# Two transformer layers with expert layers on one core: the second layer starts later, beside expert tiles in halves

## The chip, the cores and the metric

One Trainium2 chip, one of its cores. The metric is the device time of one execution in microseconds, the median of several runs; lower is better.

## The reference

Sixteen batches of 112 rows of 256 pass through four blocks, each added to its input under a gate. All arithmetic is in float32.

```python
x = x + tanh(g_xattn[0]) * attention0(layernorm(x), ctx)   # 16 heads of 16, 375 keys, full softmax
x = x + tanh(g_ffn[0])   * experts0(layernorm(x))          # 8 experts 256 -> 1024 -> 256, the best 2 of each row
x = x + tanh(g_xattn[1]) * attention1(layernorm(x), ctx)   # softmax over the 32 largest scores of a row only
x = x + tanh(g_ffn[1])   * experts1(layernorm(x))          # 16 experts of 64, the best 4, computed for all and masked
```

The first two lines are called the first layer here (layer 0 in the code), the last two the second layer (layer 1).

## The kernel before

**Slots and steps.** A layer takes a batch in 14 slots; a slot is one tile of 128 query-head rows against 375 keys. Two slots make a pair: an even slot issues both score tiles (L635) and opens on DVE with their maxima: one reduction over the pair for the first layer (L1104), two 8-wide maxima for the second (L1107, L1108). POOL negates them (L966), ACT takes the exponentials in the odd slot (L820, L823), and only then is the score bank free for the next pair. The first layer is then scaled by its sum on POOL (weigh, L974). The second layer looks for the 32 largest on DVE: rounds of match-and-replace and 8-wide maxima (select, L1110), rounds 0 and 1 in the even slot and 2 and 3 in the odd one, two or three slots after the maxima; POOL then subtracts what is left and scales (keep, L983). Five slots after the scores PE transposes the weights (L644). The other work of a batch (projections K0, K1, Q0, Q1, V01, V2, the weighted sums PV0 and PV1, the output O, the norms LN1 and LN2, the gate GATE and RANK, the second expert layer KEYS, SEL, PICK, HWT, VAL) is tied to slots by PLAN (L72).

A step is at most one slot of each layer, some stages of expert tiles, and one event. The five engines all walk the same list of steps (program(), L233), each issuing its own part in order. All stages that need a matmul bank share two banks in turn.

**Experts of the first layer.** Batches form groups of 6, 6 and 4. When the first layer has done a group, BASE0 and BASE count and place its rows on DVE, three PUT events scatter them to DRAM from POOL (indirect DMAs, L1029), and ROWS lets SP load the first sorted tiles. There are 18, 18 and 14 tiles of 128 rows. A tile is R (two transposes, L769), U0 and U1 (32 matmuls, L779, relu on ACT, L913), and D (16 matmuls, L786); SP loads the weights of tile t+2 when U1 and D of tile t are done. After the last tile three GET events gather the results on POOL (L1039), and ADD adds them on DVE (12 or 8 instructions, L1246), waiting for all of them together. A batch of the second layer may only go on when the ADD of its group is issued (due_now, L226).

**The planner.** The list follows from two tables of costs, TENSOR (PE) and VECTOR (DVE), in tenths of a microsecond. Where the second layer is due, it always goes; the first layer's slots and a tile (UNIT = 76) join when the summed PE cost is under the summed DVE cost plus BIAS = 30. Where it isn't due, the first layer goes alone with one unit in each step. A unit is D of one tile, U of the next and R of the one after. The first layer may run ahead of an unreturned group by one group's attention and 8 slots (free, L214). While the first layer is alone, its pairs alternate between both layers' score banks (WIDE, banks_of).

Walked through, the planner gives this order (388 steps, numbered from 0; a slot is written (batch, slot)):

| steps | first layer | second layer | expert tiles and events |
|---|---|---|---|
| 0-108 | up to (7,4) | | group 0: BASE0 103, BASE 104, PUT 105-107, ROWS 108 |
| 109-131 | (7,5)-(8,13) | | tiles 0-17, a unit in each step, D17 in 128; GET 128-130, ADD 131 |
| 132-192 | (9,0)-(13,4) | preparation, (0,0)-(3,13) | slots five apart; group 1: BASE0 187 to ROWS 192 |
| 193-203 | (13,5)-(14,1) | (4,0)-(4,10) | tiles 18-28, a unit in each step |
| 204-214 | four slots | (4,11)-(5,7) | three units |
| 215-224 | (14,7)-(15,2) | none | the last six tiles of group 1; GET 221-223, ADD 224 |
| 225-249 | (15,3)-(16,13) | (5,8)-(7,4) | BASE0 of group 2 at 249 |
| 250-263 | | (7,5)-(8,4) | BASE to ROWS 254; a unit in each step from 255 |
| 264-293 | | (8,5)-(10,6) | a unit in every third or fourth step; GET 290-292, ADD 293 |
| 294-387 | | (10,7)-(17,2) | |

## Time and profile before

| | us |
|---|---|
| median of 3 runs | 1881.14 (1880.64 to 1886.14) |
| the profiled execution | 1889.67 |
| its span in the trace | 1887.8 |
| PE busy | 1456.8 |
| DVE busy | 1201.2 |
| POOL busy | 899.3 |
| ACT busy | 883.1 |

Busy time is the time in which an engine had an instruction running; matmuls are pipelined and their ends modelled, so PE's figure is not PE at its peak. The granted clock is TensorE's, as a share of 2.4 GHz, mean over a stretch; it has two levels, 1.2 and 2.4 GHz. Of an idle stretch the trace names what ended it.

### The profile page before, as it was taken

Reading aid. Unit: us, or ns where it says so; the run is one execution under the profiler, and the core shown is the slowest. Engines: PE = TensorE matmul, PEld = TensorE weight load, DVE = VectorE, ACT = ScalarE, POOL = GpSimd, SP = SyncE. Lnnn points to the kernel's source line nnn. Section 1 sums busy time; section 2 is a strip of 40 time slices with the busy share of each in tenths; the row PEclk is TensorE's granted clock in tenths of the full one; section 3 lists DMA queues with packets and bytes.
Section 4 is the critical chain, followed back from the end, with each engine's and each line's share of the span. In section 5 each row is a group of like instructions: output and inputs, shape, how many; then the busy total and the mean of one; then the engine's idle time right before and its main releaser. Section 6 shows DMA issues by size and latency. Waiting matters only on the chain.

```text
span 1887.8 us, 30704 instructions
## 1 busy us (share of the span) xinstructions
PE 1456.8 (77%) x9750; PEld 1059.2 (56%) x9750; DVE 1201.2 (64%) x3809; ACT 883.1 (47%) x2662; POOL 899.3 (48%) x1320
## 2 busy tenths in 40 slices
PE   5888859996777887779989667769888566757665
PEld 3655548885454555468768545448676344434443
DVE  2333411012698988854472099984778799999994
ACT  4767624543665555445554344434444244334431
POOL 4657552123575656553343455453344544444443
PEclk9989869997887978789989877779998777787787
DMA  5000048872000000336636200047632100000000
GB/s 204 15 12 18 10 166 266 272 264 64 9 12 15 12 9 11 114 99 236 216 100 207 92 1 12 3 156 230 206 122 77 33 3 9 11 11 3 9 3 5
DMA packets 56931, 156.60 MB, mean 83 GB/s; under 512 B 14946, under 2 KB 36052, under 8 KB 43604
## 3 DMA queue, kind: packets, MB, share of 16 engines
q1 hardware_dynamic: 53700, 147.30, 23.6%
q0 software_dynamic: 3072, 7.34, 1.2%
q8 instruction: 80, 1.31, 0.3%
q14 instruction: 79, 0.65, 0.1%
HBM read 140.20 MB, written 14.42 MB: 82 GB/s over the span
## 4 chain that ended last, share of the span: by engine, by line
DVE 35%; PE 34%; POOL 12%; issue 9%; ACT 4%; POOLq 3%; DVEq 3%; DMA 1%; ACTq 0%
DVE rest L1126 15%; PE mb L779 10%; DVE tops L1134 9%; PE mb L786 9%; POOL etile L971 4%; PE sc L635 4%; PE tb L644 2%; PE mb L740 2%; POOL rden L978 2%; DVE tops L1107 2%; PE mb L688 2%; DVE tops L1108 2%; ACT hT L913 2%; PE mb L658 1%; POOLq L979 1%
## 5 line engine op out<-in xcount | busy, mean ns | idle before, releaser
L971 POOL TENSOR_TENSOR etile<-etile,rden 128x375 f32<-128x375 f32 x448 | 354.7, 813 | 44.3 <-issue 14.7
L1126 DVE MATCH_REPLACE8 rest<-tops,rest 128x375 f32<-128x375 f32 x672 | 354.7, 533 | 0.2 <-issue 0.2
L988 POOL TENSOR_TENSOR etile<-etile,rest 128x375 f32<-128x375 f32 x224 | 215.1, 981 | 277.0 <-DVE rest L1126 273.0
L644 PE MATMUL tb<-ident,etile 128*125 128x128 f32 x1344 | 270.5, 329 | 95.6 <-POOL etile L971 93.3
L644 PEld LDWEIGHTS tb<-ident,etile 128*125 128x125 f32 x1344 | 212.0, 220 | 225.0 <-issue 207.2
L1134 DVE MAX8 tops<-rest 128x8 f32<-128x375 f32 x672 | 332.9, 537 | 0.0
L1104 DVE TENSOR_REDUCE top<-sc 128x2 f32<-128x750 f32 x112 | 104.7, 935 | 348.6 <-PE sc L635 348.2
L843 ACT ACTIVATE pT<-tb 125x384 f32<-125x384 f32 x448 | 212.9, 499 | 139.3 <-PE tb L644 138.2
L823 ACT ACTIVATE etile<-sc,negm 128x375 f32<-128x375 f32 x224 | 129.3, 577 | 193.4 <-POOL negm L966 193.3
L786 PE MATMUL mb<-w,hT 128*128 128x256 f32 x800 | 186.8, 388 | 9.2 <-ACT qt L892 2.8
L779 PEld LDWEIGHTS mb<-xT,w 128*128 128x128 f32 x1600 | 186.3, 192 | 4.7 <-DVE out_row L1233 0.8
L779 PE MATMUL mb<-xT,w 128*128 128x128 f32 x1600 | 187.0, 276 | 1.3 <-ACT kT L863 0.5
L635 PE MATMUL sc<-kT,qs 32*128 32x375 f32 x512 | 142.4, 637 | 46.5 <-ACT etile L823 37.8
L820 ACT ACTIVATE etile<-sc,negm 128x375 f32<-128x375 f32 x224 | 127.6, 585 | 92.1 <-POOL negm L966 91.9
L786 PEld LDWEIGHTS mb<-w,hT 128*128 128x128 f32 x800 | 151.7, 194 | 32.7 <-ACT qt L892 3.3
L913 ACT ACTIVATE hT<-mb,b 128x128 f32<-128x128 f32 x400 | 114.0, 368 | 103.7 <-PE mb L779 103.7
L966 POOL TENSOR_SCALAR negm<-top 128x2 f32<-128x2 f32 x112 | 25.3, 226 | 277.9 <-DVE top L1104 276.9
L635 PE MATMUL sc<-kT,qt 64*128 64x375 f32 (+1 forms) x384 | 123.6, 587 | 34.4 <-ACT etile L823 25.6
L688 PE MATMUL mb<-ctxT,wk 128*128 128x375 f32 x256 | 122.5, 613 | 20.1 <-DVE X L1178 16.9
L1107 DVE MAX8 tops<-sc 128x8 f32<-128x375 f32 x112 | 61.0, 545 | 106.4 <-PE sc L635 105.5
L694 PE MATMUL mb<-wv,ctxT 128*125 128x256 f32 x384 | 101.9, 404 | 29.0 <-DVE X L1178 24.1
L1006 POOL TENSOR_TENSOR yrow<-yrow,b 128x256 f32<-128x256 f32 x50 | 36.4, 728 | 182.4 <-ACT yrow L919 182.3
(167 smaller groups left out, 2219.4 us busy)
## 6 DMA issues: line engine op xcount, KB each, us to landing
w<-in_w SPq DMA_DIRECT2D x100, 1024.0 KB, 5.0
ctxT<-in_ctxT SPq DMA_DIRECT2D x32, 375.0 KB, 3.0
b<-in_b SPq DMA_DIRECT2D x50, 128.0 KB, 4.3
xrow<-tile_rows SPq DMA_DIRECT2D x50, 128.0 KB, 4.4
tile_out<-yrow SPq DMA_DIRECT2D x50, 128.0 KB, 5.0
tile_rows<-w SPq DMA_DIRECT2D x3, 768.0 KB, 12.9
out_x<-out_row SPq DMA_DIRECT2D x16, 112.0 KB, 1.9
X<-in_x SPq DMA_DIRECT2D x1, 1680.0 KB, 10.3
```

Of the source, the lines that this page charges most:

```text
L635: pe.matmul(sc[banks_of(layer, serial(step, layer))[0]][:, i, 0:KEYS], who, kT[layer][rows, c, :], start=True, stop=True)\
L644: mm = pe.transpose(tb[k][0:KCH, t * P:(t + 1) * P], etile[layer][g % RING][:, t * KCH:(t + 1) * KCH], ident[:])
L688: mm = pe.matmul(m[:, 0:KEYS], w[layer, "k"][:, c, oc * P:(oc + 1) * P], ctxT[layer][:, c, :], start=(c == 0), stop=(c == DC - 1))
L779: mm = pe.matmul(m[:, i * TILE:(i + 1) * TILE], w1[arg % 2][:, c, at:at + P], xT[:, c, :], start=(c == 0), stop=(c == DC - 1))
L786: mm = pe.matmul(m[:, 0:D], hT[:, i, :], w2[arg % 2][:, i, :], start=(i == 0), stop=(i == FT - 1))
L823: act.activation(e[:], src[:, s % 2, 0:KEYS], ACT.Exp, bias=bias_s, scale=SCALE)\
L843: act.activation(dst, src, ACT.Copy).then_inc(t_copied[k], 1)
L913: a = act.activation(hT[:, j, :], m[:, i * TILE:(i + 1) * TILE], ACT.Relu, bias=b1t[arg % 2][:, j:j + 1])
L971: pool.tensor_tensor(e[:], e[:], rden[layer][:, s:s + 1].broadcast_to([P, KEYS]), ALU.mult)\
L988: pool.tensor_tensor(e[:], e[:], rest[(g + i) % RESTS][:], ALU.subtract)
L1126: ins = dve.match_replace(z[:], top[:, 8 * r:8 * r + 8], z[:] if r else e[:], 0.0)
L1134: linked(dve.max(tops[:, s + i, 8 * r + 8:8 * r + 16], rest[(g + i) % RESTS][:]))
```

## The change

Expert tiles are issued in half units: one has U0 and U1 of a tile and R of the next, the other has D; UNIT is 38 each. Where the second layer isn't due, a step takes two halves (DENSE). Where it is due, the planner now gives both steps of a pair their halves first and lets the first layer join afterwards, if PE's sum is still under DVE's plus 30; a lead of one sum over the other is kept up to 300 units (FORGET). The second layer's preparation is held back until the first layer has passed slot (12,0) (HOLD). BASE comes a step later, six steps without an event follow ROWS, the rows are put, gathered and added in three parts by batches, each part with its own landing semaphore, and a second-layer batch may go on when the first part of the ADD is issued. The normalised rows xn have separate tiles for the attention's norm (Q) and the experts' norm (F).

The new order, 427 steps from 0 on:

| steps | first layer | second layer | expert tiles and events |
|---|---|---|---|
| 0-111 | up to (7,7) | | group 0: BASE0 103, BASE 105, PUT 106-108, ROWS 109 |
| 112-115 | none | | none |
| 116-134 | (7,8)-(8,12) | | tiles 0-17, two halves in each step, D17 in 134 |
| 135-139 | (8,13)-(9,3) | | GET 134-136, ADD 137, 138, 139 |
| 140-178 | (9,4)-(12,0) | | |
| 179-199 | (12,1)-(13,7) | preparation, (0,0)-(1,1) | slots six apart; group 1: BASE0 191 to ROWS 197 |
| 200-203 | none | (1,2)-(1,5) | |
| 204-215 | (13,8)-(14,5) | (1,6)-(2,3) | R18, then a half in each step, to U of tile 23 |
| 216-261 | none | (2,4)-(5,7) | 25 halves, D of 23 to D of 35; six of the 23 pairs hold two; GET 260, 261 |
| 262-263 | (14,6), (14,7) | none | GET 262, ADD 263 |
| 264-297 | (14,8)-(16,13) | (5,8)-(7,13) | the same slot of both; ADD 264, 265; BASE0 of group 2 at 297 |
| 298-309 | | (8,0)-(8,11) | BASE 299, PUT 300-302, ROWS 303 |
| 310-330 | | (8,12)-(10,4) | R36, then a half in each step, to D of tile 45 |
| 331-349 | | (10,5)-(11,9) | 8 halves, two pairs hold two; GET 344-346, ADD 347-349 |
| 350-426 | | (11,10)-(17,2) | |

The diff, cut to its core:

```diff
+REST_B, REST_R, REST_A = 1, 6, 0
 
 TENSOR = {"Q1": 7, "Q0": 7, "K0": 14, "K1": 14, "V01": 20, "V2": 10, "PV0": 14, "PV1": 14, "O": 10, "XN": 4, "XQ": 4,
           "GATE": 5, "RANK": 11, "KEYS0": 19, "KEYS1": 19, "SEL": 4, "HWT0": 6, "HWT1": 6, "VAL": 37}
 VECTOR = {"O": 4, "LN1Q": 9, "LN2Q": 4, "LN1F": 9, "LN2F": 4, "PICK": 15, "VAL": 5, "GATE": 10, "GATE2": 8, "RANK": 3}
-UNIT = 76
-BIAS, EXTRA = 30, 9999
+UNIT, DENSE = 38, 2
+BIAS, BIAS0, FORGET = 30, 30, 300
+HOLD = 12, 0
...
-    for i in range(len(tiles) + 2):
-        unit = []
-        if i >= 2:
-            unit.append(("D", tiles[i - 2]))
-        if 1 <= i <= len(tiles):
-            unit += [("U0", tiles[i - 1]), ("U1", tiles[i - 1])]
-        if i < len(tiles):
-            unit.append(("R", tiles[i]))
-        yield unit
+    yield [("R", tiles[0])]
+    for i, t in enumerate(tiles):
+        yield [("U0", t), ("U1", t)] + [("R", s) for s in tiles[i + 1:i + 2]]
+        yield [("D", t)]
+
+
+def part_of(g, part):
+
+    first = [FIRST[g] + SIZES[g] * i // PUTS for i in range(PUTS + 1)]
+    return range(first[part], first[part + 1])
...
-            self.waiting = [("BASE0", self.g), ("BASE", self.g)] + [("PUT", (self.g, i)) for i in range(PUTS)] \
-                + [("ROWS", self.g)]
+            self.waiting = [("BASE0", self.g)] + [None] * REST_B + [("BASE", self.g)] + [("PUT", (self.g, i)) for i in range(PUTS)] \
+                + [("ROWS", self.g)] + [None] * REST_R
             self.stage = "dispatch"
         if self.stage == "experts" and not self.units:
-            self.waiting = [("GET", (self.g, i)) for i in range(PUTS)] + [("ADD", self.g)]
+            self.waiting = [("GET", (self.g, i)) for i in range(PUTS)] + [None] * REST_A \
+                + [("ADD", (self.g, i)) for i in range(PUTS)]
             self.stage = "return"
         if not self.waiting:
             return []
         event = self.waiting.pop(0)
+        if event and event[0] == "ADD" and event[1][1] == 0:
+            self.done = self.g
         if not self.waiting:
             if self.stage == "dispatch":
                 self.units, self.stage = list(expert_units(self.g)), "experts"
             else:
-                self.done, self.g, self.stage = self.g, self.g + 1, "attend"
-        return [event]
+                self.g, self.stage = self.g + 1, "attend"
+        return [event] if event else []
...
+        if due and one[0][0] < 0 and back.slots and back.slots[0] <= HOLD:
+            due = False
         mine = [one.pop(0) for _ in range(min(count, len(one)))] if due else [None] * count
         if not due:
             tensor = vector = 0
-        beside = None
+            for first in mine:
+                zero = back.slot()
+                unit = [stage for _ in range(DENSE) for stage in back.unit()]
+                yield Step(None, zero, unit, back.events())
+            continue
+        for first in mine:
+            tensor, vector = tensor + Step(first).tensor(1), vector + Step(first).vector(1)
+        more = 0
+        while more < min(len(mine), len(back.units)) and tensor < vector + BIAS:
+            more, tensor = more + 1, tensor + UNIT
+        beside = count == 1 or tensor < vector + BIAS0
         for i, first in enumerate(mine):
-            work = Step(first)
-            if due:
-                tensor, vector = tensor + work.tensor(1), vector + work.vector(1)
-            if i == 0:
-                beside = not due or count == 1 or tensor < vector + BIAS
             zero = back.slot() if beside else None
-            work = Step(None, zero)
-            if due and zero:
+            if zero:
+                work = Step(None, zero)
                 tensor, vector = tensor + work.tensor(0), vector + work.vector(0)
-            unit = []
-            if not due or tensor < vector + BIAS:
-                unit = back.unit()
-                tensor += UNIT if due and unit else 0
-            yield Step(first, zero, unit, back.events())
-        while due and tensor + EXTRA < vector and back.free() and not back.units:
-            for _ in range(2):
-                zero = back.slot()
-                work = Step(None, zero)
-                if zero:
-                    tensor, vector = tensor + work.tensor(0), vector + work.vector(0)
-                yield Step(None, zero, (), back.events())
+            if i >= more and back.units and tensor < vector + BIAS:
+                more, tensor = i + 1, tensor + UNIT
+            yield Step(first, zero, back.unit() if i < more else (), back.events())
+        tensor, vector = max(tensor, vector - FORGET), max(vector, tensor - FORGET)
...
-                    for i in range(SIZES[g] * TOP)[part::PUTS]:
-                        at = FIRST[g] * TOP + i
-                        pool.indirect_dma_start(io["tile_rows"],
-                                                bass.IndirectOffsetOnAxis(ap=row_of[:, at:at + 1], axis=0),
-                                                kept[:, i // TOP, :], None).then_inc(x_scattered, 16)
+                    for b in part_of(g, part):
+                        for at in (b * TOP, b * TOP + 1):
+                            pool.indirect_dma_start(io["tile_rows"],
+                                                    bass.IndirectOffsetOnAxis(ap=row_of[:, at:at + 1], axis=0),
+                                                    kept[:, b - FIRST[g], :], None).then_inc(x_scattered, 16)
                 if stage == "GET":
                     g, part = arg
                     if part == 0:
                         for k in both:
                             pool.wait_ge(y_stored[k], 16 * ((START[g + 1] + 1 - k) // 2))
-                    for i in range(SIZES[g] * TOP)[part::PUTS]:
-                        at = FIRST[g] * TOP + i
-                        pool.indirect_dma_start(mix[i], None, io["tile_out"],
-                                                bass.IndirectOffsetOnAxis(ap=row_of[:, at:at + 1], axis=0))\
-                            .then_inc(mix_landed, 16)
+                    for b in part_of(g, part):
+                        for at in (b * TOP, b * TOP + 1):
+                            pool.indirect_dma_start(mix[at - FIRST[g] * TOP], None, io["tile_out"],
+                                                    bass.IndirectOffsetOnAxis(ap=row_of[:, at:at + 1], axis=0))\
+                                .then_inc(mix_landed[part], 16)
...
-                if kind[1] == "Q" and (kind[0], "XN") in turns.at:
-                    wait_turn(dve, (kind[0], "XN"), m_filled, turns)
-                    wait_turn(dve, (kind[0], "XN"), m_evacuated, turns)
-                if kind[1] == "F" and (kind[0], "XQ") in turns.at:
-                    wait_turn(dve, (kind[0], "XQ"), m_filled, turns)
+
+                used = (kind[0], "XQ" if kind[1] == "Q" else "XN")
+                if used in turns.at:
+                    wait_turn(dve, used, m_filled, turns)
+                    if kind == (0, "F"):
+                        wait_turn(dve, used, m_evacuated, turns)
                 dve.wait_ge(rstd_ready, normed[kind])
-                dve.tensor_scalar(xn[kind[0]][:], src, mv[kind][:, 0:1], rstd[kind][:], ALU.subtract, ALU.mult)\
-                    .then_inc(xn_ready, 1)
+                dve.tensor_scalar(xn[kind][:], src, mv[kind][:, 0:1], rstd[kind][:], ALU.subtract, ALU.mult)\
+                    .then_inc(xn_ready[kind], 1)
...
-                    dve.wait_ge(mix_landed, due(mix_landed, 16 * SIZES[arg] * TOP))
+                    g, part = arg
+                    mine = part_of(g, part)
+                    dve.wait_ge(mix_landed[part], due(mix_landed[part], 16 * len(mine) * TOP))
                     for j in range(TOP):
-                        for i in range(SIZES[arg]):
-                            b = FIRST[arg] + i
+                        for b in mine:
                             at = b * TOP + j
-                            dve.scalar_tensor_tensor(X[:, b, :], mix[i * TOP + j], w_of[:, at:at + 1], X[:, b, :],
-                                                     ALU.mult, ALU.add)
+                            dve.scalar_tensor_tensor(X[:, b, :], mix[at - FIRST[g] * TOP], w_of[:, at:at + 1],
+                                                     X[:, b, :], ALU.mult, ALU.add)
                         dve.drain()
-                    dve.drain().then_inc(mix_added, 1)
+                    if part == PUTS - 1:
+                        dve.drain().then_inc(mix_added, 1)
```

## Rows read from the trace of the kernel before

**Rows 1.** The page: engines' busy time and share, then shares of the ending chain.
```profile
PE 1456.8 (77%) x9750; PEld 1059.2 (56%) x9750; DVE 1201.2 (64%) x3809; ACT 883.1 (47%) x2662; POOL 899.3 (48%) x1320
...
DVE 35%; PE 34%; POOL 12%; issue 9%; ACT 4%; POOLq 3%; DVEq 3%; DMA 1%; ACTq 0%
```

**Rows 2.** The page's 40 slices of the span: DVE, busy tenths.
```profile
DVE  2333411012698988854472099984778799999994
```

**Rows 3.** Windows (from:to, length, engines' busy us, clock, DMA): plain steps.
```profile
core 0: us, PE busy (x) PEld busy (x) DVE busy (x) ACT busy (x) POOL busy (x), PEclk, DMA share, GB/s
168.60:199.80 31.20, 27.32 (x215) 18.18 (x216) 11.22 (x30) 21.24 (x67) 19.64 (x33) 0.89 0.04 13
553.80:717.50 163.70, 130.12 (x896) 85.83 (x896) 146.46 (x461) 91.56 (x272) 98.53 (x148) 0.83 0.04 11
1092.50:1219.10 126.60, 91.82 (x631) 62.74 (x631) 117.83 (x387) 59.40 (x169) 66.87 (x95) 0.78 0.02 6
1534.80:1597.80 63.00, 41.84 (x238) 26.91 (x238) 61.05 (x202) 25.11 (x70) 29.98 (x42) 0.77 0.03 9
1579.00:1887.80 308.80, 203.28 (x1153) 129.26 (x1151) 273.46 (x907) 112.44 (x305) 137.71 (x185) 0.76 0.02 7
```

**Rows 4.** Windows, columns as in rows 3: a whole tile in each step.
```profile
268.70:437.00 168.30, 160.00 (x1137) 142.13 (x1136) 14.57 (x36) 78.77 (x263) 37.81 (x60) 1.00 0.74 243
809.80:937.20 127.40, 118.65 (x847) 99.60 (x848) 58.86 (x178) 63.70 (x207) 50.38 (x75) 0.97 0.56 188
1268.60:1330.60 62.00, 57.52 (x415) 50.63 (x416) 26.65 (x90) 29.43 (x96) 17.98 (x23) 1.00 0.72 237
```

**Rows 5.** Windows, columns as in rows 3: a whole tile now and then.
```profile
952.60:968.90 16.30, 15.48 (x81) 12.23 (x82) 9.59 (x30) 7.59 (x23) 7.44 (x12) 0.84 0.44 143
977.80:993.20 15.40, 15.40 (x132) 13.18 (x131) 9.87 (x30) 6.98 (x21) 8.51 (x13) 0.98 0.48 163
1342.50:1468.00 125.50, 108.56 (x700) 83.72 (x699) 106.12 (x350) 62.13 (x185) 53.52 (x74) 0.92 0.32 105
1403.60:1416.80 13.20, 12.53 (x110) 11.06 (x111) 8.23 (x26) 5.59 (x17) 4.40 (x6) 0.87 0.43 160
```

**Rows 6.** Timeline (start, us, engine, line) of steps 281 and 282, a whole tile.
```profile
1426.48 4.81 PE L786 MATMUL mb<-w,hT 128*128 128x256 f32 x16
...
1434.90 1.14 ACT L913 ACTIVATE hT<-mb,b 128x128 f32<-128x128 f32 x4 [0.65 <-PE mb L779]
...
1436.18 0.60 ACT L823 ACTIVATE etile<-sc,negm 128x375 f32<-128x375 f32 x1
...
1438.45 0.56 DVE L1107 MAX8 tops<-sc 128x8 f32<-128x375 f32 x1 [2.97 <-PE sc L635]
```

**Rows 7.** Windows, columns as in rows 3: preparation, dispatches and returns.
```profile
437.00:470.70 33.70, 21.10 (x129) 13.82 (x129) 8.70 (x30) 9.59 (x30) 17.18 (x21) 0.73 0.15 46
470.70:553.80 83.10, 59.92 (x423) 39.33 (x424) 67.12 (x202) 49.26 (x149) 50.20 (x80) 0.79 0.04 10
769.80:787.00 17.20, 14.59 (x52) 8.53 (x52) 15.20 (x61) 8.27 (x23) 7.93 (x14) 0.60 0.39 128
1011.50:1092.50 81.00, 61.03 (x405) 50.21 (x405) 13.55 (x33) 31.23 (x101) 29.70 (x39) 0.86 0.45 148
1219.10:1254.40 35.30, 19.39 (x104) 12.66 (x105) 31.67 (x114) 8.08 (x23) 18.46 (x24) 0.65 0.47 162
1476.90:1506.80 29.90, 11.42 (x75) 7.77 (x64) 20.65 (x64) 5.71 (x17) 16.60 (x21) 0.72 0.16 49
```

**Rows 8.** Timeline of the return of group 0.
```profile
437.57 3.70 PE L786 MATMUL mb<-w,hT 128*128 128x256 f32 x16
...
445.32 1.07 POOL L1039 DMA_INDIRECT w<-tile_out,row_of  x1 [2.83 <-issue]
...
462.76 0.94 POOL L1039 DMA_INDIRECT w<-tile_out,row_of  x1 [0.30 <-issue]
...
465.45 5.00 DVE L1246 SCALAR_TENSOR_TENSOR X<-w,w_of,X 112x256 f32<-112x256 f32 x12 [17.00 <-DMA w<-tile_out,row_of]
```

More of the change, by code:

```diff
@@ L368, in build @@
         vz = [sb(f"vz{l}", [KCH, KC, PAIRS, 3 * DK]) for l in both]
-        xn = [sb(f"xn{l}", [SEQ, D]) for l in both]
+        xn = {(l, k): sb(f"xn{l}{k}", [SEQ, D]) for l in both for k in "QF"}
         xqT = [sb(f"xqT{l}", [P, DC, SEQ]) for l in both]
@@ L461, in build @@
         rstd_ready = sem("rstd_ready")
-        xn_ready = sem("xn_ready")
+        xn_ready = {(l, k): sem(f"xn_ready{l}{k}") for l in both for k in "QF"}
         ldiff_ready = sem("ldiff_ready")
@@ L481, in build @@
         y_stored = [sem(f"y_stored{k}") for k in both]
-        mix_landed = sem("mix_landed")
+        mix_landed = [sem(f"mix_landed{i}") for i in range(PUTS)]
         mix_added = sem("mix_added")
@@ L880, in run @@
                             act.wait_ge(x_scattered, 16 * TOP * FIRST[g])
-                        act.activation(kept[:, i, :], xn[0][:], ACT.Copy)
+                        act.activation(kept[:, i, :], xn[0, "F"][:], ACT.Copy)
                     act.activation(xnT[layer][:].rearrange("p c q -> p (c q)"), m[:, 0:DC * SEQ], ACT.Copy)\
```

5 lines of the change are left out of this document (3 added, 2 removed).

## The prediction, made before the change was run

> **What bounds the kernel now.** I read the page's busy shares and its chain first [rows 1]: no engine is full (PE 77%, DVE 64%), and the chain that ended last is split almost evenly between DVE (35%) and PE (34%). A chain split like that means stages with different limits, one after the other, so the shares say nothing on the change. The slices of the page [rows 2] show it: DVE is at 0 to 4 tenths in the first ten slices, at 2 and 0 in slices 22 and 23, and at 9 only where the second layer runs. The second layer is what fills DVE. So I cut the trace into windows of whole steps (every even step opens with DVE's maxima, L1104 for the first layer, L1107 for the second; the window edges are the starts of those instructions) and read each stage's price per step.
>
> Plain steps [rows 3]: the first layer alone takes 31.2 us for 14 steps, 2.23 a step, and no engine is full. The second layer alone takes 63.0 for 14, 4.5 a step, with DVE busy 61.05 of the 63.0: this is DVE's own time. Both layers side by side take 163.7 for 28, 5.85 a step, DVE 146.5 of it.
>
> Steps with a whole expert tile each [rows 4]: 168.3/18 = 9.35 with the first layer, 62.0/6 = 10.33 with the second, 127.4/11 = 11.58 with both, PE busy 93 to 95% at a granted clock of 0.97 to 1.00. These are PE's. By differences: a second-layer step costs PE 11.58 - 9.35 = 2.23, a first-layer step 11.58 - 10.33 = 1.25, a tile 8.10, a half of one 4.05.
>
> So DVE bounds second-layer steps at 4.5, and a tile fits beside two of them only if PE's 8.1 + 2 x 2.23 = 12.6 stays under 9.0; it doesn't, but one half does (8.5). Where a whole tile stands in one step now and then, 24 steps took 125.5 instead of 24 x 4.5 = 108, so 2.9 a tile [rows 5]. Why it costs anything at that rate is in rows 6: D takes 4.81, U and R follow in the same step, ACT's relu of U (L913) stands ahead of its exponentials of the scores (L823) in its order, PE's next scores wait for those, and DVE sits 2.97 us at L1107 until they are there.
>
> The last piece are the seams [rows 7, 8]: the return of group 0 costs 33.7 us for four steps; and 81.0 us in which the second layer has no step at all (DVE busy 13.55), because its batch 6 needs group 1, whose last six tiles come beside the first layer only.
>
> **The change part by part.** The orders stand in the tables above; I sum the new one stage by stage on the profiled execution's own time.
>
> (1) Up to the last tile of group 0. BASE, PUT and ROWS come one step later, and tiles start at step 116 instead of 109. PE's queue then holds the wait for the rows behind two more slots of the first layer, which go on during it; but POOL scatters the rows behind two more negations and weighings, so the rows come some 2 us later. 18 steps with a tile each stay 18 at 9.35. D17 starts 1 us later (0 to +3) than in the trace: 438.
>
> (2) Return of group 0. In the trace the first gather is issued 7.8 us after D17 starts, gathers come 0.94 + 0.30 = 1.24 apart, the last ends 1.8 ahead of the landing, and the twelve adds (5.00) stand together behind it at 465.45 [rows 8]. In three parts, two thirds of the adds run before it, and the last 1.7 after it: 31 us instead of 33.7 (26 to 34), at 469, with the first layer at slot (9,4), not (9,0). That is 8.9 us of its work that fits in.
>
> (3) First layer alone, 39 steps: 39 x 2.23 = 87, at 556. They have both score banks, as the slots of the row have (WIDE). In the trace they ran beside the second layer for 5.85 - 4.5 = 1.35 each; this part of the change costs 39 x 0.88 = 34 us.
>
> (4) Preparation and both layers, steps 179 to 199: the trace's same 5 + 14 steps took 83.1 [rows 7]; two more at 5.85; BASE0 and BASE add 17.2 - 11.7 = 5.5 [rows 7]. 100, at 656. The layers are now six slots apart instead of five, so both open their pairs in the same step. Nothing in the trace shows that; it is bounded by DVE's busy time, 146.5/28 = 5.23, and by 1 us a step above the row; I take 5.85.
>
> (5) Four steps of the second layer alone, in which the rows of group 1 are on their way: 18, at 674.
>
> (6) Steps 204 to 215, both layers and a half tile each: PE needs 2 x 4.05 + 2 x 3.48 = 15.1 a pair; the trace has two pairs with both layers and one tile, 16.3 and 15.4 [rows 5]. Six at 16, less 3.5 because the first holds R18 only: 92.5 (87 to 105), at 767.
>
> (7) Steps 216 to 261, second layer with 25 halves: DVE 46 x 4.5 = 207. Six of the 23 pairs hold two halves; I charge these 2.9 each and the others nothing: 224.5, at 991. Ends: 207, and all 12.5 tiles at 2.9, 243.
>
> (8) Return of group 1: D35, then two second-layer steps, two of the first layer, and adds in steps 263 to 265. From D35's start, by the intervals of rows 8: first gather 7.8, four gathers 5.0, landing 1.8, adds 1.7: 16; POOL has the next gathers ahead of the first layer's negation, so both layers' scores come some 8 later; DVE has about 6 of its own work. 20 us at the seam (12 to 26) and 3.4 for the other adds: at 1015. It replaces the 81.0 of rows 7.
>
> (9) Both layers, 34 steps, of which 14 have only the first layer's last batch to finish. The row of 126.6 for 24 steps [rows 3], less ten at 5.85, gives 4.86 for such a step: 20 x 5.85 + 14 x 4.86 = 185, at 1200. The offset is now 0; same bounds as in (4).
>
> (10) 12 second-layer steps, 54, and the dispatch of group 2, 35.3 - 5.85 - 5 x 4.5 = 6.9 [rows 7]: at 1261.
>
> (11) R36, then ten pairs with two halves each (the planner's lead of up to 300 units lets them in densely): 4.5 + 10 x 12.6, at 1391.5. PE sets this; the dearest pair of the trace with one tile took 13.2 [rows 5].
>
> (12) Steps 331 to 349: 19 x 4.5, two pairs with two halves 5.8, and the return of group 2 as it is now, 29.9 - 18 = 11.9 [rows 7]: 103, at 1495.
>
> (13) From slot (11,10) on, 77 steps of the second layer alone are in both: 308.8 [rows 3]. End: 1804, against 1887.8.
>
> The split of xn takes away DVE's wait for PE's transposes; it lies under the terms above and I cost it at nothing (a gain of 1 at most per batch). SP's order moves with the steps: loads for tile t+2 still go out one half after U1 or D; at 12.6 us a tile they have more room than at 9.35.
>
> So the 84 us come from this: the second layer starts 85 later, but its run shortens from 1417 to 1248: 32 of the 50 tiles now stand beside it, in halves, where 26 did, whole, and the 81 us without it are gone.
>
> **The rivals.** (a) Halves cost as much as wholes. If the 2.9 comes from ACT's order and not from the sum of PE's work, each U pays it: (7) goes to 243, (11) to 13.2 a pair, (12) by 6: 18.5 + 6 + 6 = 30, so 1828. For it: rows 6, where U's relu is the step before the exponentials. Against: without D ahead of it U ends some 4 us sooner, and DVE's stall there was 3.
>
> (b) The clock. Spread halves leave PE gaps where whole tiles kept it at 1.00 [rows 4]; beside second-layer steps the granted clock is 0.77 [rows 3]. A D took 4.81 in such a stretch [rows 6] and 3.70 in the dense one [rows 8]: 1.1 a half. Where PE sets the pace there are 48 halves (12 + 20 + 16 in pairs of two), so +53: 1851. Against: the sparse whole tiles were granted 0.92 [rows 5].
> The Trainium skill, page "TensorE: Matmul & The Clock Gate", section "Loop structure matters more than you think", says to keep matmuls back to back, as waits between bursts send the clock down. The granted clocks of rows 3 and 4 agree with it.
>
> (c) Slower: the two layers in step. With offsets 6 and 0 the PE waits for both layers' score banks ahead of the first score matmul (in scores(), L612 on), so the slower layer's exponentials hold both. If ACT's work of a pair then stood in line with DVE's, a pair would take (146.5 + 91.6)/14 = 17.0 [rows 3] and not 11.7; on the 24 pairs in which both have scores, +127: 1925. It decides from 3.5 a pair on (84/24). Against: DVE has four matches and four maxima to run between, so ACT's work has cover.
>
> (d) It doesn't do what it says: the halves wait for weights or rows, so that the second layer stalls as in the 81.0 window. The dense windows move 188 to 243 GB/s beside the same loads and PE stays over 90% busy there [rows 4], so I give it little; half of the gain lost is 1840.
>
> **How the numbers follow.** The span of 1804 is 1.9 short of the execution's time (1889.67 for 1887.8), and the median of the runs shown is 8.5 below that: 1804 + 1.9 - 8.2 = 1798. Chances: forecast 0.66, (a) 0.13, (b) 0.10, (c) 0.06, (d) 0.05. The low end takes both-layer steps at DVE's 5.23 (-23), (7) at 207 (-17): 1758; the high end holds (a) and (b): 1855. A measurement of this kernel tells 0.3% (6 us) from no change. Slower is (c) but for its mildest part, 0.05; same, 0.02, lies between (c) and (d); faster 0.93.
>
> **What would show it.** The second layer's first maxima (L1107) near 569; no stretch of 80 us without L1107; the window of steps 310 to 330 near 130 us with PE over 90%; pairs with both layers near 11.7; the last 77 steps unchanged at 309. Pairs with both layers at 15.2 or more would make the prediction wrong, and so would a granted clock under 0.85 in steps 310 to 330.

## The result, and the profile after

The changed kernel takes 1854.7 us (median of 4 runs, 1847.8 to 1864.3) against 1881.9 of the kernel before beside it: a ratio of 0.9855, 95% interval 0.9806 to 0.9904. It is faster, as forecast, by 27 us and not by 84. The profiled execution took 1852.09, its span 1850.3. The span's miss is 46 us (1804 forecast); the other 10 or so lie between the profile and the median, where I had taken off 8.2 (the kernel before shows 8.5) and the median came 2.6 above the profiled run. The median lies just inside the stated range of 1758 to 1855, and that is luck: the upper end stood for the rivals (a) and (b), and neither came.

The page first: busy times and the ending chain, then DVE in 40 slices, which answer to [rows 1, 2].

```profile
PE 1437.3 (78%) x9750; PEld 1048.4 (57%) x9750; DVE 1206.0 (65%) x3809; ACT 881.2 (48%) x2662; POOL 902.0 (49%) x1320
...
PE 33%; DVE 31%; POOL 13%; issue 10%; ACT 7%; POOLq 4%; DVEq 2%; DMA 1%; ACTq 0%
```
```profile
DVE  2333321002435975578889588999876899999994
```

The busy times are what they were: no work went away, it only stands elsewhere. The slices show the hole in the middle (2 and 0) filled: from the 19th slice to the last but one they stand at 8 and 9, but for a 5 at the return of group 1 and a 7 and 6 where PE sets the pace. In the chain DVE fell from 35% to 31% and ACT rose from 4% to 7%. That is a first hint that the end hangs more on hand-overs between engines and less on DVE's own time.

The windows, cut at the starts of L1110 and L1113 (L1104 and L1107 of before; the new code stands some lines lower), columns as in [rows 3]: return of group 0; steps 178 to 199; 204 to 215; 216 to 261; return of group 1; 264 to 295; 310 to 329; from slot (11,10) on.

```profile
core 0: us, PE busy (x) PEld busy (x) DVE busy (x) ACT busy (x) POOL busy (x), PEclk, DMA share, GB/s
435.20:469.90 34.70, 17.54 (x166) 12.96 (x159) 12.27 (x25) 11.66 (x36) 21.51 (x26) 0.71 0.15 44
...
551.40:669.80 118.40, 85.46 (x498) 54.18 (x499) 83.20 (x258) 60.10 (x182) 71.28 (x105) 0.75 0.19 62
...
687.60:794.30 106.70, 96.06 (x651) 74.35 (x652) 61.86 (x201) 56.03 (x177) 48.15 (x71) 0.95 0.38 124
794.30:1031.10 236.80, 205.10 (x1414) 162.12 (x1414) 201.88 (x659) 114.00 (x346) 103.58 (x142) 0.95 0.37 124
1031.10:1050.90 19.80, 6.00 (x33) 4.24 (x32) 4.76 (x9) 3.33 (x11) 14.65 (x18) 0.73 0.28 86
1050.90:1235.30 184.40, 129.75 (x939) 87.79 (x940) 164.72 (x521) 86.61 (x252) 100.42 (x146) 0.81 0.03 9
...
1310.40:1434.70 124.30, 113.47 (x799) 94.59 (x792) 88.48 (x292) 65.04 (x203) 53.22 (x71) 1.00 0.56 186
1541.90:1850.30 308.40, 201.35 (x1141) 127.26 (x1139) 273.13 (x906) 112.07 (x303) 135.10 (x181) 0.75 0.02 7
```

Against the prediction's sum (a stage cut inside a pair of steps is split in half; the terms sum to 1802.6, as the prediction rounded on its way to 1804):

| stage, with the prediction's number | forecast | measured | miss |
|---|---|---|---|
| (1) to the last tile of group 0 | 438 | 435.2 | -3 |
| (2) return of group 0 | 31 | 34.7 | +4 |
| (3) first layer alone, up to step 177 | 84.8 | 81.5 | -3 |
| (4) steps 178 to 199 | 102.2 | 118.4 | **+16** |
| (5) four steps of the second layer | 18 | 17.8 | 0 |
| (6) steps 204 to 215 | 92.5 | 106.7 | **+14** |
| (7) steps 216 to 261 | 224.5 | 236.8 | **+12** |
| (8) return of group 1 | 20 | 19.8 | 0 |
| (9), (10) steps 264 to 309, with the late adds | 249.3 | 259.5 | **+10** |
| (11) steps 310 to 330 | 130.5 | 128.4 | -2 |
| (12) to slot (11,10) | 103 | 103.1 | 0 |
| (13) the rest | 308.8 | 308.4 | 0 |

The skeleton held: the second layer's first maxima came at 567.6 (569 forecast), the 81 us without it are gone, steps 310 to 329 are PE's at a clock of 1.00. Four stages are each 10 to 16 too long, and all four hold both layers or spread halves. In (7) DVE is busy for 201.88 of 236.8, 35 us short; since the halves' price was the heart of the forecast, I went there first.

The pairs of (7) show where it is: all pairs with a half take 8.3 to 11.1 us, but those at slot 6 took 13.29, 14.37, 14.38 and 13.11; behind slot (11,10), where there are no halves, a pair at slot 6 takes 9.43. The timeline of the pair at (3,6) in the changed kernel (start, us, engine, line; in brackets the idle time before it and what ended it):

```profile
876.28 0.59 PE L721 MATMUL mb<-wo,attnT 128*112 128x256 f32 x2
...
876.71 1.89 PE L699 MATMUL mb<-wv,ctxT 128*125 128x256 f32 x8
...
880.75 0.99 DVE L1140 MAX8 tops<-rest 128x8 f32<-128x375 f32 x2
881.66 0.47 DVE L1185 SCALAR_TENSOR_TENSOR X<-mb,tgates,X 112x256 f32<-112x256 f32 x1
...
882.18 5.47 PE L785 MATMUL mb<-xT,w 128*128 128x128 f32 x32 [3.58 <-DVE X L1185]
...
888.96 0.60 ACT L829 ACTIVATE etile<-sc,negm 128x375 f32<-128x375 f32 x1
...
890.27 0.90 PE L640 MATMUL sc<-kT,qs 32*128 32x375 f32 x4 [0.26 <-ACT etile L829]
...
891.24 0.56 DVE L1113 MAX8 tops<-sc 128x8 f32<-128x375 f32 x1 [4.87 <-PE sc L640]
```

The output projection O (L721) had its matmul bank (in PSUM) full at 876.87. DVE adds it to X (L1185) behind two select rounds, at 881.66. U of the tile needs that bank and stands 3.58 us on PE; ACT's relus wait for U, the exponentials (L829) for the relus, the next scores (L640) for the exponentials, and DVE sits 4.87 us. DVE pays in the end for having come late to one bank. At (2,6) it is the D half that waits, 2.44 us. The window rows of the same kernel add a second part:

```profile
868.00:876.00 8.00, 8.00 (x82) 6.14 (x79) 7.37 (x23) 2.97 (x9) 2.40 (x4) 1.00 0.63 194
...
882.20:885.00 2.80, 2.80 (x17) 2.80 (x18) 2.75 (x9) 0.00 (x0) 0.00 (x0) 0.68 0.00 0
```

Ahead of the wait the granted clock was 1.00, behind it 0.68 in the mean, which is a mixture of its levels of 1.2 and 2.4 GHz: U took 5.47 us.

### The profile page after: what moved, and what is told of

Its sections match the earlier page's. It is cut to its first block, busy times and chain, and to the rows that moved or that the text cites. A ratio compares the mean times of both kernels' runs of the same rounds, so it can differ in the third digit from the quotient of the medians.

```text
span 1850.3 us, 30740 instructions
## 1 busy us (share of the span) xinstructions
PE 1437.3 (78%) x9750; PEld 1048.4 (57%) x9750; DVE 1206.0 (65%) x3809; ACT 881.2 (48%) x2662; POOL 902.0 (49%) x1320
## 4 chain that ended last, share of the span: by engine, by line
PE 33%; DVE 31%; POOL 13%; issue 10%; ACT 7%; POOLq 4%; DVEq 2%; DMA 1%; ACTq 0%
DVE rest L1132 14%; PE mb L785 10%; PE mb L792 8%; DVE tops L1140 8%; POOL etile L977 6%; PE sc L640 5%; POOL rden L984 3%; PE tb L649 2%; DVE tops L1113 2%; POOLq L985 2%; PE mb L766 2%; PE mb L693 2%; DVE tops L1114 2%; POOL w L1045 1%; PE mb L746 1%
## 5 line engine op out<-in xcount | busy, mean ns | idle before, releaser
L994 POOL TENSOR_TENSOR etile<-etile,rest 128x375 f32<-128x375 f32 x224 | 215.1, 982 | 347.4 <-DVE rest L1132 346.5
L977 POOL TENSOR_TENSOR etile<-etile,rden 128x375 f32<-128x375 f32 x448 | 356.0, 816 | 40.4 <-issue 11.8
L849 ACT ACTIVATE pT<-tb 125x384 f32<-125x384 f32 x448 | 217.0, 500 | 187.5 <-PE tb L649 185.9
L1110 DVE TENSOR_REDUCE top<-sc 128x2 f32<-128x750 f32 x112 | 104.5, 934 | 256.5 <-PE sc L640 256.1
L785 PE MATMUL mb<-xT,w 128*128 128x128 f32 x1600 | 197.1, 283 | 18.9 <-DVE X L1185 10.7
L785 PEld LDWEIGHTS mb<-xT,w 128*128 128x128 f32 x1600 | 193.0, 199 | 25.2 <-DVE X L1185 11.9
L829 ACT ACTIVATE etile<-sc,negm 128x375 f32<-128x375 f32 x224 | 128.8, 575 | 158.1 <-POOL negm L972 158.0
L640 PE MATMUL sc<-kT,qs 32*128 32x375 f32 x512 | 135.0, 618 | 40.9 <-ACT etile L826 18.7
L640 PE MATMUL sc<-kT,qt 64*128 64x375 f32 (+1 forms) x384 | 131.2, 593 | 33.3 <-ACT etile L829 29.6
L1113 DVE MAX8 tops<-sc 128x8 f32<-128x375 f32 x112 | 61.4, 548 | 142.0 <-PE sc L640 141.4
L693 PE MATMUL mb<-ctxT,wk 128*128 128x375 f32 x256 | 118.7, 596 | 9.1 <-DVE lrow L1190 3.6
L1132 DVE MATCH_REPLACE8 rest<-tops,etile 128x375 f32<-128x375 f32 x224 | 117.6, 532 | 0.0
L663 PE MATMUL mb<-pT,vz 125*32 125x112 f32 x3072 | 93.9, 275 | 24.0 <-ACT pT L849 22.6
## 6 DMA issues: line engine op xcount, KB each, us to landing
tile_rows<-w SPq DMA_DIRECT2D x3, 768.0 KB, 13.4
```

The source lines that it names most:

```text
L640: pe.matmul(sc[banks_of(layer, serial(step, layer))[0]][:, i, 0:KEYS], who, kT[layer][rows, c, :], start=True, stop=True)\
L693: mm = pe.matmul(m[:, 0:KEYS], w[layer, "k"][:, c, oc * P:(oc + 1) * P], ctxT[layer][:, c, :], start=(c == 0), stop=(c == DC - 1))
L785: mm = pe.matmul(m[:, i * TILE:(i + 1) * TILE], w1[arg % 2][:, c, at:at + P], xT[:, c, :], start=(c == 0), stop=(c == DC - 1))
L829: act.activation(e[:], src[:, s % 2, 0:KEYS], ACT.Exp, bias=bias_s, scale=SCALE)\
L849: act.activation(dst, src, ACT.Copy).then_inc(t_copied[k], 1)
L977: pool.tensor_tensor(e[:], e[:], rden[layer][:, s:s + 1].broadcast_to([P, KEYS]), ALU.mult)\
```

## The experiments

**Theory A, and its rival B.** A: the miss of (7) is DVE's late addition of O. B: it is the U halves themselves, through ACT's order (the prediction's rival (a)). One edit tells them apart: O ahead of the select rounds, the list of steps unchanged.

```diff
+                late = step.todo(False)
+                if late and late[0][:2] == (1, "O"):
+                    run(*late.pop(0))
...
-                for layer, stage, arg in step.todo(False):
+                for layer, stage, arg in late:
                     run(layer, stage, arg)
```

> The changed kernel with one thing moved: at the second layer's slot 6 DVE adds the output O into X, which frees the matmul bank, ahead of its selection rounds instead of behind them. Theory A (a half tile at slot 6 waits in PE's order for the bank that O holds, and DVE frees it only after 4.3 us of selection): pairs of the second layer at slot 6 with a half tile fall from 14.4 us to about 10.5, pairs of both layers at slot 6 by some 2, in all 25 to 35 us less than the changed kernel (1852 to about 1822). Rival B (such a pair is dear because PE's work in it, O, V01, V2 and the half, adds up): they stay at 13 or more and the total moves by less than 5 us.

1831.5 us (1828.1 to 1837.0), 0.9709 [0.9685, 0.9732] of the kernel before: 23 less than the changed kernel, where I expected 25 to 35. The same pair in this kernel, and its window of steps 216 to 259:

```profile
876.70 0.47 DVE L1185 SCALAR_TENSOR_TENSOR X<-mb,tgates,X 112x256 f32<-112x256 f32 x1
...
877.35 3.73 PE L785 MATMUL mb<-xT,w 128*128 128x128 f32 x32
...
882.40 0.60 ACT L829 ACTIVATE etile<-sc,negm 128x375 f32<-128x375 f32 x1
...
885.21 0.52 DVE L1113 MAX8 tops<-sc 128x8 f32<-128x375 f32 x1
```
```profile
796.80:1008.00 211.20, 190.66 (x1374) 151.20 (x1375) 192.67 (x629) 110.42 (x335) 99.68 (x137) 0.97 0.42 138
```

U starts 0.65 us behind the addition's start instead of standing for it, and takes 3.73 instead of 5.47: of the 4.94 us that the pair lost (14.37 to 9.43), some 1.7 was the clock. The six pairs at slot 6 that hold halves and no first layer fell by 2.7 to 4.9 each, and the plain pair of both layers at (6,6) from 14.94 to 11.84: 27 us together. Pairs of the second layer alone without a half did not fall at slot 6 (9.43 and 9.80 at (12,6)). A is shown, B falls: the U halves are as they were. The profiled executions lie only 15 apart (spans of 1850.3 and 1835.3), as elsewhere more pairs rose than fell, by 1 to 2 us each; why they did I didn't follow.

The same edit in the kernel before asks whether the stall came with the change.

> The kernel before, with one edit: VectorE takes the second layer's output projection off its PSUM bank ahead of the select rounds of its step and not behind them. Theory A (the projection's bank holds up the next product of an expert tile wherever a tile stands in that step): the kernel before issues its tiles whole and few of them meet that step, some four or five pairs at 4 us, so 15 to 20 us, 1862 to 1867 us. Rival (the wait came only with the halves): the same as the kernel before, within 4 us.

1873.6 us, 0.993 [0.9908, 0.9951], some 10 less. The steps at (1,6), (2,6) and (3,6) went from 9.82 each to 5.38. So it was there before, inside [rows 3], three times and without a tile, and once beside a tile (15.00 to 12.62 at (4,6)); the change met it more often. The size forecast was too high: up to the return of group 2 the profiled run is 16 ahead, behind it some 2 are lost again, as pairs at slot 6 there take up to 0.7 more, and the medians lie 10 apart.

**Carried one step further.** If whatever frees PE should come ahead of select, the expert norm at slot 8 should too.

```diff
-                if late and late[0][:2] == (1, "O"):
-                    run(*late.pop(0))
+                for one in [w for w in late if w[0] == 1 and w[1] in ("O", "LN2F")]:
+                    late.remove(one)
+                    run(*one)
```

> The changed kernel with the output projection taken first (as in the run that gave 1831.5 us) and, in the same manner, the second layer's expert norm (xn1F, slot 8) ahead of the select rounds of its step. Theory A carried on (whatever frees TensorE's next product and stands behind select rounds costs, where a half is queued behind it): the eight or so pairs at slot 8 that hold halves fall from 10.4-10.5 us by the 1 to 1.2 us in which VectorE sits idle for the scores that follow the half, so 5 to 10 us in all, 1821 to 1827 us. Rival (at slot 8 the half fits into the select rounds already, and the pair is TensorE's own time): no change, 1828 to 1834 us.

1862.2 us (1860.3 to 1864.3), 0.9879 [0.9861, 0.9898]: 29 slower than the kernel with O alone, against both forecasts. A pair at (12,8) shows it:

```profile
1586.26 0.42 DVE L1143 BATCH_NORM_STATS2 stats1F<-X 112x6 f32<-112x256 f32 x1
...
1587.71 1.58 POOL L977 TENSOR_TENSOR etile<-etile,rden 128x375 f32<-128x375 f32 x2
...
1589.74 0.57 POOL L1018 TENSOR_TENSOR rstd1F<-rstd1F,neg_half 112x1 f32<-112x1 f32 x1
...
1590.42 0.41 DVE L1156 TENSOR_SCALAR xn1F<-X,mv1F,rstd1F 112x256 f32<-112x256 f32 x1 [2.59 <-POOL rstd1F L1018]
```

The norm needs the reciprocal deviation from POOL, and POOL has the keep (L994) and the scaling (L977) of the last select ahead of it. The select rounds were the cover for that wait; ahead of them, DVE itself stands, 2.59 us here and 33.9 over 13 of the 16 batches: the rest from slot (11,10) on takes 326.5 instead of the 311.4 with O alone. O could go first because its input was complete; the norm could not.

**Halves or wholes.** D of a tile is held back and issued in the step of the next U; the list of steps, and what a pair holds in the long run, is the same.

```diff
-            return self.units.pop(0) if self.units else []
+            unit = self.units.pop(0) if self.units else []
+            if [stage for stage, _ in unit] == ["D"] and self.units:
+                self.kept = unit
+                return []
+            unit, self.kept = self.kept + unit, []
+            return unit
```

> The changed kernel with the same list of steps, but the second product of an expert tile is held back and issued in the step that issues the first product of the next tile, so that one step of two holds a whole tile's work and the other none. Theory (a half spread over every step is hidden beside both layers' vector work, a whole one sticks out): each of some 30 tiles costs 0.3 to 0.8 us more, so 10 to 25 us, 1865 to 1880 us, and the stretch in which the second layer runs with halves alone takes 245 to 260 us instead of 236.8. Rival (what counts is TensorE's work in a pair of steps, and a pair holds both halves either way): within 5 us of the changed kernel, 1850 to 1860 us.

1909.2 us (1904.0 to 1911.4), 1.0131 [1.0099, 1.0163] of the kernel before: 54 more than the changed kernel, more than twice the upper end of what I expected. Steps 216 to 261 took 260.3 instead of 236.8, the stretch from (10,6) to (11,9) 113.9 instead of 98.9. PE at (3,8) in that kernel, with DVE's two lines:

```profile
902.58 5.03 PE L797 MATMUL mb<-w,hT 128*128 128x256 f32 x16
907.45 3.73 PE L790 MATMUL mb<-xT,w 128*128 128x128 f32 x32
...
911.33 0.90 PE L645 MATMUL sc<-kT,qs 32*128 32x375 f32 x4
```
```profile
901.64 0.39 DVE L1161 TENSOR_SCALAR xn1F<-X,mv1F,rstd1F 112x256 f32<-112x256 f32 x1
...
912.30 0.56 DVE L1118 MAX8 tops<-sc 128x8 f32<-128x375 f32 x1 [6.19 <-PE sc L645]
```

PE's order has the transposes of xn1F first; DVE delivers them behind its rounds, and then 8.76 us of a whole tile stand ahead of the next scores: DVE idle 6.19, the pair 15.46 against 10.52. With halves the same late start has only half a tile behind it. The spreading into halves is the part of the change without which it would lose.

**The holding back of the second layer.** HOLD at -2: the second layer starts behind the first return, as in the kernel before; all else as changed.

```diff
-HOLD = 12, 0
+HOLD = -2, 0
```

> The changed kernel without the holding back: the second layer starts as soon as group 0 has returned, halves and the rest unchanged. Its steps stop again, at (5,7), while eleven tiles of group 1 come beside the first layer. Theory E (what gains is that the second layer never stops for group 1): by the stage prices of the trace 45 to 55 us more than the changed kernel, about 1900, no better than the kernel before. Rival F (the halves gain and the late start is a cost of some 34 us): 1820 to 1850.

1883.6 us, 0.9988 [0.9971, 1.0005]: no difference from the kernel before, as theory E has it, but 29 above the changed kernel and not 45 to 55. The window in which the second layer has no step:

```profile
959.90:1079.40 119.50, 100.67 (x704) 85.29 (x705) 11.46 (x29) 47.77 (x157) 31.99 (x45) 0.97 0.57 189
```

It is longer than before (119.5 against 81.0, [rows 7]), since the tiles of group 1 start later in this order and more of them are left for it. Halves without the later start gain nothing here, and the later start with whole tiles lost (the run before): they are worth something only together.

**The seam in (4): scatters or parity?** One run splits each PUT into two events of two scatters, one opens the layers five slots apart, as before.

```diff
-REST_B, REST_R, REST_A = 1, 6, 0
+REST_B, REST_R, REST_A = 1, 3, 0
...
-            self.waiting = [("BASE0", self.g)] + [None] * REST_B + [("BASE", self.g)] + [("PUT", (self.g, i)) for i in range(PUTS)] \
+            self.waiting = [("BASE0", self.g)] + [None] * REST_B + [("BASE", self.g)] + [("PUT", (self.g, i)) for i in range(2 * PUTS)] \
...
+                    mine = [at for b in part_of(g, part // 2) for at in (b * TOP, b * TOP + 1)]
+                    for at in mine[part % 2 * len(mine) // 2:(part % 2 + 1) * len(mine) // 2]:
```

> The changed kernel with the scatters of a group in six events of two (group 2: one to two) instead of three of four, in place of three of the empty steps after ROWS. Theory C (four scatters of 1.24 us stand ahead of the negations of both layers in POOL's order, and PE and DVE wait for these): steps 194 to 199 fall from 40 us to about 31, total about 8 us less than the changed kernel. Rival D (these steps are dear because both layers now open their pairs in the same step): steps 194 to 199 stay at 37 or more, total within 3 us.

```diff
-HOLD = 12, 0
+HOLD = 11, 13
```

> The changed kernel with the second layer let in one step earlier, so that the layers are five slots apart in the first stage with both, as in the kernel before, and pairs open in alternate steps. Theory D (pairs that open together cost more): the sixteen steps from slot (0,0) on fall from 102 us to about 86 to 92, total 10 to 15 less than the changed kernel. Theory C (the scatters cost it): these steps change by less than 5, total within 5 us of the changed kernel.

With the split, 1858.4 (1854.7 to 1868.1): no gain in total. At the seam, the pair at step 196 fell from 17.14 to 13.01 and the one behind it stayed (13.37), so steps 194 to 199 took 36.1 instead of 40.2, between the two forecasts. The total says nothing on this, since the same split stretched the dispatch of group 0: PE got the rows of its first tile 8.8 us later. The changed kernel, then the split:

```profile
266.65 0.66 PE L775 MATMUL mb<-ident,xrow 128*128 128x128 f32 x2 [4.26 <-DMA xrow<-tile_rows]
```
```profile
275.48 0.66 PE L775 MATMUL mb<-ident,xrow 128*128 128x128 f32 x2 [15.75 <-DMA xrow<-tile_rows]
```

With the offset of five, 1853.8 (1843.5 to 1861.2): no difference either; the sixteen steps from (0,0) on took 102.6 instead of 102.2. But that sum hides two differences. The first fourteen took 79.1 instead of 88.8, a lead as in theory D, and the last pair 23.5 instead of 13.4. The first six hold no event; in the kernel before (five apart), the odd start and the changed kernel they took

```profile
484.20:514.20 30.00, 23.38 (x133) 15.54 (x123) 23.29 (x69) 16.45 (x50) 16.06 (x27) 0.83 0.05 14
561.50:592.90 31.40, 25.25 (x143) 17.17 (x142) 23.29 (x68) 16.58 (x50) 16.14 (x27) 0.78 0.05 13
567.60:601.60 34.00, 26.29 (x133) 15.59 (x133) 22.29 (x67) 15.32 (x47) 13.70 (x23) 0.75 0.04 12
```

So pairs that open together cost some 2.6 us there; parity is a part of the miss, and what it costs beside the events this run doesn't separate. The trace of the changed kernel, then of the odd start:

```profile
647.81 0.94 POOL L1035 DMA_INDIRECT tile_rows<-kept,row_of  x1 [0.30 <-issue]
648.77 0.27 POOL L972 TENSOR_SCALAR negm<-tops 128x2 f32<-128x2 f32 x1
...
649.08 0.57 ACT L829 ACTIVATE etile<-sc,negm 128x375 f32<-128x375 f32 x1 [4.41 <-POOL negm L972]
...
656.46 0.56 DVE L1113 MAX8 tops<-sc 128x8 f32<-128x375 f32 x1 [2.66 <-PE sc L640]
```
```profile
654.74 0.94 POOL L1035 DMA_INDIRECT tile_rows<-kept,row_of  x1 [0.30 <-issue]
655.75 0.24 POOL L972 TENSOR_SCALAR negm<-tops 128x2 f32<-128x2 f32 x1
...
664.12 0.56 DVE L1113 MAX8 tops<-sc 128x8 f32<-128x375 f32 x1 [8.17 <-PE sc L640]
```

Each scatter holds POOL for 1.24 us (0.94 and 0.30 ahead of it), and the second layer's maxima, there at 640.3, were negated at 648.77, behind four of them; ACT, PE and DVE follow. With the other offset the stall moved with the scatters to the last pair. That is some 4 to 5 of the +16: the pair at 196 was 5.4 over the 11.7 of a pair with both layers, and the split gave 4.1 back.

**Additions by batches.** The first addition waits for all three parts.

```diff
-                    dve.wait_ge(mix_landed[part], due(mix_landed[part], 16 * len(mine) * TOP))
+                    for p in range(PUTS) if part == 0 else ():
+                        dve.wait_ge(mix_landed[p], due(mix_landed[p], 16 * len(part_of(g, p)) * TOP))
```

> The changed kernel, same steps, but the first of the three additions of a group waits until all three parts of the group's rows have landed. Theory (additions by batches shorten the return, as the prediction said): each of the two returns that stand on the path lasts 6 to 10 us longer, so 12 to 20 us, 1867 to 1875 us. Rival (the return lasts as long as its last part, and the early additions only fill time that was waited out anyway): within 3 us of the changed kernel.

1870.2 us (1867.1 to 1872.7), 15.5 more. DVE's first additions in the return of group 1, in this kernel and in the changed one:

```profile
1062.94 1.83 DVE L1255 SCALAR_TENSOR_TENSOR X<-w,w_of,X 112x256 f32<-112x256 f32 x4 [24.02 <-DMA w<-tile_out,row_of]
```
```profile
1039.26 2.78 DVE L1254 SCALAR_TENSOR_TENSOR X<-w,w_of,X 112x256 f32<-112x256 f32 x4 [5.72 <-DMA w<-tile_out,row_of]
```

DVE waits 24.02 us for the last landing instead of 5.72 for the first, and works off what was left behind. Steps 134 to 139 take 39.2 instead of 34.7, the return of group 1 44.1 instead of 37.9 (steps 262 to 265). The first of these is more than the 2.7 that term (2) had for it.

**The first layer's price beside halves.** With O first, the first layer kept out of pairs that hold halves; the second layer then goes on during the return of group 1.

```diff
-        beside = count == 1 or tensor < vector + BIAS0
+        beside = count == 1 or not more and tensor < vector + BIAS0
```

> The changed kernel with the output projection taken first (the run that gave 1831.5 us) and one more edit: steps of the first layer do not join a pair of steps that holds halves, so twelve of its steps move from beside halves to behind the second group's return, and the second layer no longer stands still during that return. Theory (a pair with both layers and a half costs 17.8 us, 5.5 us above the plain pair of both layers, because TensorE's work sticks out there): the twelve steps cost 1 to 1.3 us each less, and the 20 us in which the second layer stood still in the return are partly filled, so 15 to 30 us less than without the edit, 1800 to 1817 us. Rival (the second layer alone beside the return and the longer stretch of both layers give it back, since the first layer's steps are the cheapest to hide anywhere): within 5 us of 1831 us.

1830.8 us (1822.3 to 1841.1): no difference, as the rival has it. But the stage itself is a clean measurement, since steps 204 to 215 hold the same tiles and the same second-layer slots in both kernels:

```profile
681.00:756.50 75.50, 70.81 (x464) 58.04 (x463) 53.77 (x177) 38.89 (x122) 32.89 (x45) 0.96 0.52 171
```

75.5 us instead of 106.7 (107.0 with O first), PE busy 70.81 instead of 96.06. Twelve first-layer steps cost 31.2 there, 2.6 each, of which PE's own time is 25.25/12 = 2.10. So the theory has its gain, and most of it is given back. From step 204 to the pair behind BASE0 of group 2 this kernel is 23 us ahead: 557.9 to (8,8), where the kernel with O first takes 545.2 to (8,0), eight steps of 4.5 less. From there to (11,10) it takes 270.7 for 44 slots of the second layer against 288.9 for 52, so 18 are lost and some 5 are left, less than these medians can tell: group 2 is dispatched later, its last tiles crowd, and the second layer now stands still at its return (36.1 us for two of its steps, 344 to 351). The stop has moved from one group to the next.

On top of the norm the same edit brings the same.

> The last but one edit (projection and norm first) together with the first layer kept out of pairs that hold halves. If a first-layer step costs 2.6 us beside halves because TensorE has no time left there, and the earlier run lost its gain to chance in the stages that both kernels share, this one is 6 to 10 us below the projection-and-norm kernel; if the first layer's steps cost the same wherever they stand, it is within 4 us of it.

1859.1 us (1856.0 to 1863.3), 3 less than without it.

**The best version** is O first alone; run once more beside these:

> The changed kernel with the output projection taken first, once more beside the two others of this call, with no further edit: 1826 to 1837 us on the theory that the first run told the kernel's time; outside of it, differences below 10 us between calls mean nothing.

1833.1 us (1826.7 to 1837.2), 0.9715 [0.9692, 0.9738]. It beats both kernels. What the empty steps behind ROWS and the separate tiles of xn are worth was not run apart and isn't shown.

## Why the prediction was right and wrong

*The sign and the skeleton* were right, terms (1) to (3), (5), (8), (11) to (13), within 4 us each. Where PE sets the pace, 12.6 a pair from differences of stages held, and so did DVE's 4.5 where nothing else stands in the way. In (12) that is partly luck: it holds a pair that waits for O's bank (14.37 at (10,6), 9.71 with O first), and other steps came out that much cheaper. The signs that the prediction named came as well, with 12.19 for the 11.7 of a pair of both layers; they test this skeleton and not the price of a half.

*(7), +12.* The step that failed is "I charge these 2.9 each and the others nothing". Nothing was charged for a half that meets a late release. It was near rival (a)'s end in size (243 with the 2.9 on every tile, 236.8 measured), but not its mechanism: the wait is for O's bank, a D half meets it as a U half does, and ACT's order only hands it on. With it gone the stage takes 211 up to step 259, plus the last pair's 9.5, which is 4 under the forecast. The price was in the trace of before, as 9.82 us for a step at slot 6 (5.38 with O first); I averaged over it in [rows 3].

*(6), +14.* The step that failed is the 1.25 for a first-layer step on PE, a difference of two stage rates (11.58 - 10.33) from stages that held other work too. [Rows 3] had it directly: PE is busy 27.32 us in 14 steps of the first layer alone, 1.95 each. Measured beside halves it was 2.10, and 12 x 0.85 = 10 of the 14. PE was busy 90% of the stage, so it was PE's bound, as forecast, at a wrong price.

*(4), +16.* The step that failed is taking the 83.1 of the same slots in the kernel before as the price, with 5.5 added for BASE0 and BASE and nothing for PUT and ROWS beside two layers. In the kernel before, PUT and ROWS stood beside both layers in four later steps, from 787.0 to 809.8, 5.7 each and no dearer than others; here they were. Slot by slot, the first six steps from (0,0) took 34.0 instead of 30.0, the four with BASE0 and BASE 28.0 instead of 25.9 (20.4 and the 5.5), the four with PUT and ROWS 26.8 instead of 19.1, and the two from (1,0) 13.4 instead of 11.7: some 4, 2, 8 and 2 over. Of the 8 the split shows 4.1 to be scatters ahead of the negations; of the first 4, 2.6 go with the layers' opening together, for which the prediction had allowed up to 1 us a step and taken nothing. The cause of the rest stays open.

*(9) and (10), +10.* The pair behind the return cost 18.16, 3 over what the price and its adds came to. The nine pairs of steps 266 to 283 took 109.7, 12.19 in the mean instead of 11.7; 3 of these 4.4 are the pair at slot 6 (14.94, with O first 11.84). The others, up to the end of the dispatch of group 2, I didn't follow.

*Rivals.* (b) fell as a whole: granted clock 0.95 in steps 216 to 261 and 1.00 in 310 to 329, where it asked for slow halves. In one place it lived: behind five of the six waits of a half for O's bank the products took 5.3 to 5.5 us instead of 3.7, U at (3,6) 5.47 behind a wait of 3.58 and 3.73 without it; at (9,6) D took 3.72 behind a wait of 2.44. The Trainium skill, page "TensorE: Matmul & The Clock Gate", section "Loop structure matters more than you think", wants matmuls back to back so that the clock stays up. The traces agree with it but for the wait at (9,6). (c) fell: pairs with both layers and no event took 12.19 in the mean, far from 15.2. (d) fell: the halves never waited for weights.

*The end of the sum.* The 8.2 between a profiled run and the median belonged to one run of before and not to the kernel; some 10 of the 57 are that.

## What to carry to other kernels

Before work is spread finely beside a busy engine, list for each release of a shared bank what stands ahead of it on the releasing engine: the finer the work, the more often it meets one. Move such a release forward only if its own inputs are complete by then, as the projection's were and the norm's were not. And check a price got by differencing two stages against the busy time of a stage that holds that work alone.

## What the runs showed of the hardware

A third of the stall at (3,6) was the clock, 1.7 of the 4.94 us: the granted clock was 1.00 up to the end of one wait of 3.58 us and 0.67 in the product behind it, and I had counted on its mean over a stage. It need not come: in the run with the additions held together, same steps, the wait at (3,6) was shorter, the clock stayed at 1.00, and the pair took 12.74 instead of 14.37.

```profile
890.22 3.84 PE L785 MATMUL mb<-xT,w 128*128 128x128 f32 x32 [2.67 <-DVE X L1185]
```

The same tile work took 23.5 us more as whole tiles than as halves in steps 216 to 261 (260.3 against 236.8), of which 8.7 are PE's busy time (213.79 against 205.10); for the rest PE stood.
